# A new TensorE batch order and both normalisation scalings moved to GpSimd, in a fused embedding, attention and ternary FFN kernel

### What is the reference?

```python
# 128 images -> 16 patch tokens each, joined with 32 text tokens: h is 128 x 48 x 256, f32
p = x.reshape(B, C, NP, PS, NP, PS).transpose(0, 1, 2, 4, 3, 5)   # NP=4, PS=16
p = p.transpose(0, 2, 3, 1, 4, 5).reshape(B, NP * NP, 768)
h = jnp.concatenate([jnp.einsum('bnf,of->bno', p, W) + b + pos_emb, txt], axis=1)

# attention, 16 heads of 16, on layernorm(h)
x = _layernorm(h) @ W_qkv + b_qkv
x = x.reshape(Bv, 16, 48, -1)                     # a plain reshape, heads are groups of rows
q, k, v = jnp.split(x, 3, axis=-1)
qk = jnp.einsum('bhse,bhte->bhst', q, k) * (512 ** -0.5)
attn = softmax(qk + causal_mask, axis=-1)
sa = jnp.einsum('bhst,bhte->bhse', attn, v).reshape(Bv, Sv, -1)
h = h + sa @ W_out + b_out

# ternary FFN on layernorm(h)
xn = (y - mu) * rsqrt(var + 1e-3) * ln_gamma + ln_beta            # y = layernorm(h)
beta = mean(abs(weight)); w_q = clip(round(weight / (beta + 1e-5)), -1, 1)
gamma = max(abs(xn))                              # over the whole tensor
xq = clip(xn * 128 / gamma, -128 + 1e-5, 128 - 1e-5)
h = h + (xq @ w_q) * (gamma * beta / 128)
```

### What was edited?

On TensorE the scores of a unit become one batch, behind the stages of part 0; the value products of unit t - 2 follow at once, then the stages of part 1, the turn of unit t - 1, and the stages of parts 2 and 3. The transposed probabilities are held without their padding, 96 columns instead of 128 for each pair of slots, and ScalarE's copy reads only those. The six scalings of an iteration, z1 and z2, are taken from VectorE and given to GpSimd, with the same two operations on 128 x 256 elements: z2 in t = 6 behind the low halves, z1 in t = 7, one iteration earlier than it was. VectorE waits for these before it overwrites the statistics.

```diff
--- before.py
+++ after.py
@@ -101,7 +101,7 @@
         Sm = [sb(f"Sm{i}", [P, SLOTS, S]) for i in range(2)]
         mx = [sb(f"mx{i}", [P, SLOTS]) for i in range(2)]
         Pr = [sb(f"Pr{i}", [P, SLOTS, SP2]) for i in range(2)]
-        PT = [sb(f"PT{i}", [P, 4, P]) for i in range(2)]
+        PT = [sb(f"PT{i}", [P, 4, 2 * S]) for i in range(2)]
         OT = sb("OT", [P, S, 32])
 
         O = sb("O", [P, S, 32])
@@ -207,28 +207,25 @@
         def pe_iteration(pe, s, par, prev, cur, nxt, emb):
             for t in range(8):
                 pe_stages(pe, s, par, prev, nxt, emb, t, -1)
-                if cur:
-                    pe_scores(pe, s, par, t, 0, prev)
                 pe_stages(pe, s, par, prev, nxt, emb, t, 0)
                 if cur:
-                    pe_scores(pe, s, par, t, 1, prev)
-                pe_stages(pe, s, par, prev, nxt, emb, t, 1)
+                    pe_scores(pe, s, par, t, prev)
                 if u := unit(s, par, t - 2, prev, cur):
                     pe_values(pe, *u)
-                pe_stages(pe, s, par, prev, nxt, emb, t, 2)
+                pe_stages(pe, s, par, prev, nxt, emb, t, 1)
                 if u := unit(s, par, t - 1, prev, cur):
                     pe_turn(pe, *u)
+                pe_stages(pe, s, par, prev, nxt, emb, t, 2)
                 pe_stages(pe, s, par, prev, nxt, emb, t, 3)
 
-        def pe_scores(pe, s, par, t, part, prev):
+        def pe_scores(pe, s, par, t, prev):
 
             c, hh = t % 4, t // 4
-            if part == 0:
-                if t == 0:
-                    pe.wait_ge(qk_t, after(s, 6, 6))
-                if t >= 2 or prev:
-                    pe.wait_ge(s_ev, after(s, 8, t - 1))
-            for slot in range(4 * part, 4 * part + 4):
+            if t == 0:
+                pe.wait_ge(qk_t, after(s, 6, 6))
+            if t >= 2 or prev:
+                pe.wait_ge(s_ev, after(s, 8, t - 1))
+            for slot in range(8):
                 for v in range(2):
                     g = 16 * hh + 2 * slot + v
                     for low in range(2):
@@ -236,8 +233,7 @@
                                               qT16[par][32 * c:32 * c + 32, g * S:(g + 1) * S, 1],
                                               kT16[par][32 * c:32 * c + 32, g * S:(g + 1) * S, 1 - low],
                                               start=(low == 0), stop=(low == 1))
-            if part == 1:
-                mm.then_inc(s_mm, 1)
+            mm.then_inc(s_mm, 1)
 
         def pe_turn(pe, us, up, un):
 
@@ -263,7 +259,7 @@
                     for hu in range(2):
                         mm = nc.tensor.matmul(psO[hu][32 * c:32 * c + D + 1, (2 * kk + v) * S:(2 * kk + v + 1) * S],
                                               vT[up][64 * hu:64 * hu + S, g, :],
-                                              PT[un % 2][64 * hu:64 * hu + S, kk, 64 * v:64 * v + S],
+                                              PT[un % 2][64 * hu:64 * hu + S, kk, S * v:S * v + S],
                                               start=True, stop=True)
             mm.then_inc(o_mm, 1)
 
@@ -398,7 +394,8 @@
                     act.wait_ge(p_mm, after(us, 8, un + 1))
                     if un >= 2 or not (us == 0):
                         act.wait_ge(o_mm, after(us, 8, un - 1))
-                    nc.scalar.activation(PT[un % 2][:], psP[:], ACT.Copy).then_inc(p_ev, 1)
+                    nc.scalar.activation(PT[un % 2][:].rearrange("p k (v s) -> p k v s", v=2),
+                                         psP[:].rearrange("p k (v s) -> p k v s", v=2)[:, :, :, 0:S], ACT.Copy).then_inc(p_ev, 1)
                 if prev and t == 7:
                     act_norm2(act, s - 1, 1)
                 if cur:
@@ -497,8 +494,27 @@
 
                 if nxt and t in (3, 4, 6):
                     pool_low(pool, s + 1, (3, 4, 6).index(t))
+                if prev and t == 6:
+                    pool_norm(pool, s - 1, mv2, rs2, r2, z2, zz2)
                 if emb and t == 4:
                     power1(pool, s + 2)
+                if emb and t == 7:
+                    pool_norm1(pool, s + 2)
+
+        def pool_norm1(pool, s):
+
+            if s >= 1:
+                pool.wait_ge(h_mm, after(s - 1, 2, 2))
+            if s >= 3:
+                pool.wait_ge(c_mm, after(s - 3, 2, 2))
+            pool_norm(pool, s, mv1, rs1, r1, z1, zz1)
+
+        def pool_norm(pool, s, mv, rs, ready, z, done):
+
+            pool.wait_ge(ready, after(s, 1, 1))
+            for r in range(R):
+                nc.gpsimd.tensor_scalar(z[:, r, :].unsqueeze(1), H[:, s:s + 1, r * E:(r + 1) * E], mv[:, r, 0:1],
+                                        rs[:, r:r + 1], ALU.subtract, ALU.mult).then_inc(done, 1)
 
         def pool_low(pool, s, r):
 
@@ -539,13 +555,6 @@
                                                    ALU.mult, ALU.add).then_inc(s_ev, 1)
                     dve.wait_ge(s_ev, after(s, 8, t + 1))
                     nc.vector.tensor_reduce(mx[t % 2][:], Sm[t % 2][:], AX.X, ALU.max).then_inc(s_max, 1)
-                if nxt and t == 0:
-                    dve.wait_ge(r1, after(n, 1, 1))
-                    if not (s == -1):
-                        dve.wait_ge(h_mm, after(s, 2, 2))
-                    for r in range(R):
-                        nc.vector.tensor_scalar(z1[:, r, :].unsqueeze(1), H[:, n:n + 1, r * E:(r + 1) * E], mv1[:, r, 0:1],
-                                                rs1[:, r:r + 1], ALU.subtract, ALU.mult).then_inc(zz1, 1)
                 if emb and t == 0:
                     dve_embed(dve, s + 2, par)
                 if nxt and t == 1:
@@ -591,16 +600,11 @@
                     dve_project(dve, n, p, 2, 1)
                 if prev and t == 5:
                     dve.wait_ge(w_ev, after(s - 1, 3, 3))
+                    if s >= 2:
+                        dve.wait_ge(zz2, after(s - 2, 3, 3))
                     stats(dve, s - 1, st2, mv2, bn2, av2)
                 if nxt and t == 5:
                     dve_turn(dve, n, p, 1)
-                if prev and t == 6:
-                    dve.wait_ge(r2, after(s - 1, 1, 1))
-                    if not (s == 1):
-                        dve.wait_ge(t_mm, after(s - 2, 2, 2))
-                    for r in range(R):
-                        nc.vector.tensor_scalar(z2[:, r, :].unsqueeze(1), H[:, s - 1:s, r * E:(r + 1) * E],
-                                                mv2[:, r, 0:1], rs2[:, r:r + 1], ALU.subtract, ALU.mult).then_inc(zz2, 1)
                 if nxt and t == 7:
                     dve_turn(dve, n, p, 2)
 
@@ -614,6 +618,8 @@
 
             dve.wait_ge(ld_e[par], (s - par) * 24 + 48)
             dve.wait_ge(ld_t[par], (s - par) * 16 + 32)
+            if s >= 1:
+                dve.wait_ge(zz1, after(s - 1, 3, 3))
             stats(dve, s, st1, mv1, bn1, av1)
 
         def dve_embed(dve, s, par):
@@ -743,6 +749,7 @@
                 pool.wait_ge(wq_all, 1)
                 pool.wait_ge(w_o, 16 * 2)
                 power1(pool, 0)
+                pool_norm1(pool, 0)
 
                 pool.wait_ge(wq_hi, 1)
                 flat16 = wq16[:].rearrange("p w k n -> p w (k n)")
```

### Where does the old version spend its time?

The page is one execution under the profiler, slowest core; times in us unless marked ns, Lnnn a source line. Parts: engine busy times, 40 slices in busy tenths (PEclk is TensorE's granted clock), DMA queues, the critical chain, the costliest instruction groups (busy, mean ns, idle before and its releaser), DMA issues.

```text
span 702.8 us, 23927 instructions
## 1 busy us (share of the span) xinstructions
PE 575.6 (82%) x10400; PEld 424.6 (60%) x10400; DVE 535.9 (76%) x999; ACT 348.9 (50%) x675; POOL 307.6 (44%) x333
## 2 busy tenths in 40 slices
PE   4374989998989898989898989898999899853554
PEld 3242666676767676767676767676776667642333
DVE  4563678788888888888888888888878877534697
ACT  0131645455555555555555555556564736332562
POOL 0332535354535353636363636363636353200554
PEclk9576999999999999999999999999999896765699
DMA  7101010101010101010101010100000000000133
GB/s 231 55 29 46 2 49 3 47 2 48 3 48 2 48 3 48 2 48 2 49 3 47 3 47 3 47 2 25 3 10 2 3 3 3 2 1 0 78 126 157
DMA packets 11848, 23.29 MB, mean 33 GB/s; under 512 B 2144, under 2 KB 5856, under 8 KB 11744
## 3 DMA queue, kind: packets, MB, share of 16 engines
q1 hardware_dynamic: 11744, 21.77, 9.2%
HBM read 13.37 MB, written 6.29 MB: 28 GB/s over the span
## 4 chain that ended last, share of the span: by engine, by line
DVE 37%; PE 35%; issue 13%; POOL 8%; ACT 4%; DMA 1%; SPq 1%; POOLq 0%; DVEq 0%; ACTq 0%
PE psA L329 6%; PE psO L264 6%; PE psA L304 6%; DVE Sm L537 5%; PE psS L235 5%; DVE qT L649 4%; PE psP L248 4%; DVE z L602 4%; DVE O L560 4%; DVE qkv L639 3%; DVE kT L649 3%; POOL kp L510 3%; DVE mx L541 3%; DVE st L654 2%; PE psC L365 2%
## 5 line engine op out<-in xcount | busy, mean ns | idle before, releaser
L485 POOL TENSOR_TENSOR Pr<-Sm,mx 128x384 f32<-128x384 f32 x128 | 109.7, 858 | 256.9 <-DVE mx L541 249.1
L401 ACT ACTIVATE PT<-psP 128x512 f32<-128x512 f32 x128 | 78.0, 609 | 179.4 <-PE psP L248 179.0
L537 DVE SCALAR_TENSOR_TENSOR Sm<-psS,small,mask 128x384 f32<-128x384 f32 x128 | 76.3, 596 | 80.9 <-PE psS L235 80.9
L329 PE MATMUL psA<-wq,hT 128*128 128x384 f16 x576 | 113.6, 337 | 17.9 <-DVE qkv L639 15.6
L264 PE MATMUL psO<-PT,vT 48*17 48x48 f32 x4096 | 115.9, 209 | 1.9 <-ACT PT L401 1.8
L264 PEld LDWEIGHTS psO<-PT,vT 48*17 48x17 f32 x4096 | 96.4, 97 | 33.0 <-issue 27.1
L248 PE MATMUL psP<-ident,Pr 128*128 128x128 f32 x512 | 87.5, 296 | 8.2 <-ACT Pr L406 8.2
L235 PEld LDWEIGHTS psS<-kT,qT 32*48 32x48 f16 x4096 | 65.8, 98 | 42.0 <-issue 39.6
L235 PE MATMUL psS<-kT,qT 32*48 32x48 f16 x4096 | 82.4, 182 | 1.4 <-DVE kT L649 1.4
L329 PEld LDWEIGHTS psA<-wq,hT 128*128 128x128 f16 x576 | 50.2, 100 | 53.7 <-DVE qkv L639 17.7
L406 ACT ACTIVATE Pr<-Pr 128x384 f32<-128x384 f32 x128 | 66.8, 522 | 15.8 <-POOL Pr L485 15.8
(11 more groups left out here) (97 smaller groups left out, 803.8 us busy)
## 6 DMA issues: line engine op xcount, KB each, us to landing
xp<-x_patches SPq DMA_DIRECT2D x16, 384.0 KB, 3.5
out<-H SPq DMA_DIRECT2D x16, 384.0 KB, 2.3
H<-txt_whole SPq DMA_DIRECT2D x16, 240.0 KB
H<-emb SPq DMA_DIRECT2D x32, 40.0 KB
tw_sb<-tok_w SPq DMA_DIRECT2D x1, 768.0 KB, 5.1
O<-w_qkv SPq DMA_DIRECT2D x1, 768.0 KB, 6.2
H<-emb SPq DMA_DIRECT2D x16, 48.0 KB
bq_sb<-b_qkv SPq DMA_DIRECT2D x1, 384.0 KB, 7.2
```

Of the source, the lines that this page charges most:

```text
L329: mm = nc.tensor.matmul(A_bank(par, 3 + 2 * r + ch)[:, 0:384], hT16[:, hw, k, r * P:(r + 1) * P], wq16[:, ww, k, ch * 384:(ch + 1) * 384], ...
L401: nc.scalar.activation(PT[un % 2][:], psP[:], ACT.Copy).then_inc(p_ev, 1)
L485: nc.gpsimd.tensor_tensor(Pr[t % 2][:, :, 0:S], Sm[t % 2][:], mx[t % 2][:].unsqueeze(2).to_broadcast([P, SLOTS, S]), ALU.subtract).then_in ...
L537: nc.vector.scalar_tensor_tensor(Sm[t % 2][:], psS[t % 2][:, :, 0:S], unscale, mask[:].unsqueeze(1).to_broadcast([P, SLOTS, S]), ALU.mult, ...
```

### How fast was the old version?

| | |
|---|---|
| median of 3 runs | 704.67 us (698.94 to 710.16) |
| the profiled execution | 704.63 us, span 702.8 us, mean granted TensorE clock 0.919 |
| PE (TensorE matmul) | 575.6 us busy, 82% |
| DVE (VectorE) | 535.9 us, 76% |
| ACT (ScalarE) | 348.9 us, 50% |
| POOL (GpSimd) | 307.6 us, 44% |
| chain that ended last, by engine | DVE 37%; PE 35%; issue 13%; POOL 8%; ACT 4% |

### What happened to the run time?

Run time went up by 13.7%.

| | before | after |
|---|---|---|
| median of 4 runs | 705.12 us | 798.32 us |
| ratio to before, 95% interval | | 1.1373 [1.1255, 1.1491] |
| the profiled execution, its span | 704.63 us, 702.8 us | 798.12 us, 796.3 us |
| mean granted TensorE clock | 0.919 | 0.865 |
| mean length of an iteration | 35.52 us | 42.38 us |

The change makes the kernel 13.7% slower. (The ratio is that of the means and leaves out one execution of before, 710.16 us, which was 1.6% above its fastest; the two medians alone differ by 93.2 us, 13.2%.) The length of an iteration is the mean distance between the starts of GpSimd's bias addition into H (one in each iteration), over the last 13 such distances. The iterations hold 13 x 6.86 = 89.2 of the 93.5 us by which the span grew; 4.9 us more come before the second mark, where the pipeline fills, and 0.6 us less behind the last.

What follows compares the result with a forecast made beforehand. An iteration of about 35 us was taken as bound by a chain alternating between TensorE and VectorE. Delay less credits came to about 2.3 us in each of 14 iterations, 32 us: 704.7 + 32 = 737 us, range 700 to 762.

Steps and rivals of the forecast that it cites:

- The start of z2: On GpSimd z2 stands behind the last projection's low halves, themselves about 0.5 us later, and starts near 337.9 us.
- The length of z2: Three GpSimd pieces, 0.66 us each at most (half a 512-element subtraction), perhaps 0.4; z2 ends about 3 us later.
- The filling of the wait: In TensorE's wait for z2, only value products done ahead fill it; the next iteration is delayed 2 to 3 us.
- The order: On TensorE, the probabilities' turn fills the first projection's eviction wait, giving back 0.5 us; z1's later turn costs as much.
- z1's scaling: On VectorE, z1 was not on the chain: after it VectorE waited for TensorE's scores.
- The strongest case for the other outcome: GpSimd's scaling short, ScalarE's copies earlier, mid-iteration closing up without z2: 1 us less each, about 690 us; over 2% faster: 0.15.

### Why was the prediction right in its direction and wrong in its size?

The main cause of the measured 13.7% is the move of the second normalisation's scaling (z2) from VectorE to GpSimd. There it stands behind the low halves (the subtractions that make the second f16 parts of q and k), takes 3.65 us instead of 1.98, and holds TensorE idle for 4.6 us in every iteration; behind that wait TensorE runs at a lower clock for a while. With z2 alone put back on VectorE the kernel took 714.2 us instead of 798.3; the medians of before in the two sessions were 709.2 and 705.1 us.

The growth of an iteration, 35.52 to 42.38 us, falls into three terms. TensorE's new order, with the narrower copy of the probabilities: 0.77 us (with both scalings left on VectorE an iteration was 36.29 us). z2 later: 4.57 us (from there to 40.86 us, the changed kernel with TensorE kept busy in its wait). The clock: 1.52 us. The middle one can be read from the traces as well, counted from GpSimd's subtraction of the maxima in unit 5 (t = 5): with the order alone VectorE had z2 ready 7.2 us behind it, and in the change GpSimd had it after 11.8 us. Of these 4.6 us, 2.9 are a later start and 1.7 the longer work. No run put z2 ahead of the low halves on GpSimd, so what a better place there would give is not known. The terms are differences of means, and before's mean holds two of thirteen iterations in which the clock fell as well; at full clock throughout, an iteration is 35.26 us before, 36.35 with the order alone and 40.90 with TensorE kept busy, so that the order is 1.09 us, z2 4.55 and the clock, on the change, 1.48.

- Forecast: slower, 737 us, range 700 to 762. Measured: 798 us. The direction and its cause, z2 behind GpSimd's low halves, held; the sum of 2.3 us an iteration should have been 6.9. Three terms were too small: the length of z2 on GpSimd, the clock, put at nothing, and the order, put at nothing net; and one credit, for a wait that other work fills, was not there.
- The start of z2, behind the low halves: "z2 starts near 337.9 us", which is 8.4 us behind the subtraction of unit 5. Right: 8.1 us.
- The length of z2: "0.66 us a piece as an upper estimate", taken as half of a GpSimd subtraction of 512 elements. This is the first step that failed. A piece took 1.23 us, so three took 3.65 us where 1.2 to 2.0 were forecast. A subtraction of two tensors is another kind of instruction than one with per-partition scalars, and its time per element was no bound: GpSimd's tensor subtraction of 384 elements took 0.84 us in the same trace. With one of z2's two operations left out a piece still took 0.93 us. The page that bears on this, the Trainium skill's GPSIMD Engine Reference, section "Engine selection", calls GpSimd with one input "roughly line-rate"; read as VectorE's rate, that gives an estimate of about VectorE's own 0.66 us a piece. The trace does not agree: 1.23 us, 1.9 times as long.
- The filling of the wait: "Only the value products now done ahead of the wait fill it. I put the delay ... at 2 to 3 us." This gave back something that was not there. The embedding product behind the wait is held by ScalarE (eviction of the turned z2, then the value copies), so it follows the turn by 2.1 us whether the value products stand between or not: 2.13 us before, 2.13 us with the order alone. At full clock TensorE's order decides how much of the wait looks idle, not when the next iteration starts. At the lower clock it does move the product: with both scalings on GpSimd and the old order the value products behind the turn took 1.47 us instead of 0.86, and the embedding product followed the turn by 3.6 to 3.8 us, not 2.5; yet an iteration took 41.91 us there and 42.38 with the new order, so the new order still won nothing on the whole. z2 came 4.95 us later than before, and the embedding product 5.3.
- The clock was not in the forecast: 1.52 us an iteration in the mean, 19 us. In one of the slower iterations the granted clock was 0.50 for 5.3 us behind a wait of 4.6 us, and the embedding product took 2.90 instead of 1.53 us. With 9 products of constants in the wait the clock stayed at 1.00 and the kernel took 779.0 us. The forecast saw the longer wait and did not ask what TensorE does after it. The Trainium skill's page TensorE: Matmul & The Clock Gate, section "Why this matters for your kernels", warns of idle gaps between bursts of matmuls for this reason. The traces agree in the main: the clock fell behind every wait of 4.6 and of 3.7 us, and stayed at 1.00 behind the 1.2 us wait in ten of before's twelve iterations. In the other two it fell to 0.67 for 5.2 us, so the length of that one wait does not decide it alone; and behind waits of one length, 4.6 us, the embedding product took anything from 1.89 to 2.90 us.
- The order: a gain of 0.5 us where TensorE waits for VectorE to empty the first projection's bank, against a loss as large because z1 (the first normalisation's output) is turned one batch later, net nothing, was forecast. The gain was there (that wait fell from 1.2 to 0.5 us), but the loss was larger: a new wait of 0.9 us for the turned z1 ahead of the projection, and z2, the attention output and the middle of the iteration each 0.2 to 0.4 us later. The net is 0.77 us an iteration between the means and 1.09 us at full clock. By the medians the order alone cost 3.8 us, 0.6% [0.3, 1.0] by the ratio; the two profiled executions are 7.6 us apart, and before's times spread by 20 us in one session with its clock, so this term is the least certain of the three.
- That z1's scaling was not on the path was right: on GpSimd an iteration ahead of its need it costs and gains nothing measurable (36.38 against 36.29 us an iteration), although it is as slow there as z2.
- The strongest case for the other outcome, that the middle of the iteration closes up with less work on VectorE, did not happen: with z1 alone off VectorE the engine was busy 24 us less and the time did not fall, and with z2 off it too, its later arrival (4.56 us by the timelines) is found whole in the iteration (4.57 us).

### What carries over to other kernels?

Move work to another engine only with a duration of that very kind of instruction on that engine, and look first at what stands ahead of it in that engine's list and at who waits for its result: of two equal scalings, the one that nobody waited for was free and the other cost 84 to 88 us. A wait that grows on TensorE must be priced twice, once for itself and once for the slower clock that can follow it; here that was 1.5 us an iteration beside 4.6. When a wait is filled by moving work ahead of it, check whether another engine's chain sets the next start; if it does, the filling gains nothing.

### What did the runs show of the hardware that was not expected?

- GpSimd takes 1.23 us for a subtraction and multiplication by per-partition scalars on 128 x 256 f32, 0.93 us for the subtraction alone, and 0.84 us for a subtraction of two tensors on 128 x 384 with the second broadcast. VectorE took 1.98 us for z2's three pieces in before and 1.56 us for z1's; GpSimd 3.65 and 3.64 us.
- In one iteration, after an idle wait of 4.6 us, TensorE's granted clock was 0.50 for 5.3 us although the engine was busy throughout (5.25 us of 5.3). The same wait cost less in others (the product behind it took 1.89 to 2.90 us), and before had a fall to 0.67 for 5.2 us in two iterations behind a wait of 1.15 us. After 3.7 us of waiting the clock fell too, and the embedding product that began 2.5 us after the end of the wait took 2.16 us, between 1.53 us at full clock and 2.90 us.
- Products of constants into a bank that is overwritten afterwards keep the clock up: 9 of them in 4.15 us of waiting were worth 19 us of 798; 14 of them took 6.31 us, overran the wait by about 1.5 us and gained nothing.
